# Reordering VectorE's queue in the layer 0 units of a two-layer cross-attention kernel

### What does this kernel compute?

```python
# layer 0 (head size 32)
qn, kn, vn = layer_norm(x), layer_norm(ctx), layer_norm(ctx)      # shared gain and shift
Q, K, V = qn @ wq + bq, kn @ wk + bk, vn @ wv + bv
attn = softmax(einsum('bqhd,bkhd->bhqk', Q, K) / sqrt(32))
x = x + einsum('bhqk,bkhd->bqhd', attn, V) @ wo + bo
x = x + gelu(layer_norm2(x) @ w1 + b1) @ w2 + b2
# layer 1 (head size 64)
attn = softmax(einsum('bqhd,bkhd->bhqk', (x @ Wq) / sqrt(64), ctx @ Wk) - 0.5)
out = layer_norm(einsum('bhqk,bkhd->bqhd', attn, ctx @ Wv) @ Wfc + x) * gamma + beta
```

### What does the change do?

In layer 0 alone: the copy `place_max` comes ahead of `k_lo` in slots 4 and 10 (the low half of K, which both have in the same slot). The evacuations of projections 10 and 13 (two of V's tiles), done in slots 15 and 21 by ScalarE and VectorE, are done in slots 16 and 22, which puts them behind `place_max`. The fifth context tile is turned, and copied, in slot 19 and not 18.

```diff
         self.evac[-1] = self.evac[-1] + self.proj[-1][-1:]
+        if layer == 0:
+            for a in (10, 13):
+                self.evac[at[a] + 1].remove(a)
+                self.evac[at[a] + 2].append(a)
 ...
-        self.ctx = {2: 0, 5: 1, 8: 2, 12: 3, 18: 4, 20: 5} if layer == 0 else {}
+        self.ctx = {2: 0, 5: 1, 8: 2, 12: 3, 19: 4, 20: 5} if layer == 0 else {}
 ...
-                    if layer == 0 and proj and j in sl.k_lo:
-                        k_lo(s, sl.k_lo[j])
                     if outs and j == sl.out_t:
                         out_copy(s, par, b - 2 if layer == 0 else b - 1)
 ...
                         if g == NG - 1 and proj:
                             place_max(s, ("max", g), par, 0)
+                    if layer == 0 and proj and j in sl.k_lo:
+                        k_lo(s, sl.k_lo[j])
                     if t == PV_T + HG - 1:
```

### What does the profiler show before the change?

The page is one execution under the profiler, slowest core; times in us unless marked ns, Lnnn a source line. Parts: engine busy times, 40 slices in busy tenths (PEclk is TensorE's granted clock), DMA queues, the critical chain, the costliest instruction groups (busy, mean ns, idle before and its releaser), DMA issues.

```text
span 1502.4 us, 31432 instructions
## 1 busy us (share of the span) xinstructions
PE 1383.5 (92%) x12804; PEld 873.3 (58%) x12804; DVE 883.9 (59%) x1567; ACT 685.1 (46%) x1319; POOL 458.2 (30%) x504
## 2 busy tenths in 40 slices
PE   5889899999998659999899999999999999999996
PEld 2445566666665435545455666666666666666654
DVE  5857788778777656713444445555545455545564
ACT  3445566666655444512124444444444444444431
POOL 3303556666566752020001112121111121211222
PEclk9989999999999878999999999999999999999999
DMA  7416434343354006123342423234243221433320
GB/s 204 122 46 160 118 96 124 111 142 87 111 154 110 15 22 212 57 92 115 140 112 61 108 43 67 77 69 108 61 108 69 79 64 43 108 68 89 97 73 31
DMA packets 120188, 141.73 MB, mean 94 GB/s; under 512 B 51821, under 2 KB 94317, under 8 KB 117997
## 3 DMA queue, kind: packets, MB, share of 16 engines
q1 hardware_dynamic: 120045, 139.74, 34.2%
HBM read 63.52 MB, written 22.18 MB: 57 GB/s over the span
## 4 chain that ended last, share of the span: by engine, by line
PE 45%; DVE 3%; issue 1%; ACT 1%; POOL 0%; POOLq 0%; ACTq 0%; DVEq 0%
PE attn_p_proj L1049 16%; PE attn_p_proj L1044 14%; PE attn_p_max L1069 3%; PE attn_p_sc L1249 2%; PE attn_p_sc L1100 2%; PE attn_p_sc L1099 2%; PE attn_p_pv L1128 1%; PE attn_p_proj L1189 1%; PE attn_p_pv L1127 1%; PE attn_p_pv L1129 1%; DVE attn_nmax L1566 1%; PE attn_p_max L1189 1%; DVE attn_knat L1599 1%; ACT attn_probs L1359 1%; ACT attn_knat L1388 0%
## 5 line engine op out<-in xcount | busy, mean ns | idle before, releaser
L1566 DVE TENSOR_REDUCE attn_nmax<-attn_p_max 100x1 f32<-100x722 f32 x256 | 231.8, 905 | 155.0 <-PE attn_p_max L1069 152.5
L763 POOL TENSOR_TENSOR attn_probs<-kernel_w_first,attn_probs 128x400 f16<-128x400 f32 x96 | 90.8, 945 | 672.1 <-ACT attn_probs L1359 672.1
L1049 PE MATMUL attn_p_proj<-kv_w_v,attn_ctxT 128*128 128x512 f16 (+1 forms) x1152 | 264.3, 379 | 0.0
L763 POOL TENSOR_TENSOR attn_probs<-attn_p,attn_probs 128x400 f16<-128x400 f32 x192 | 204.6, 1072 | 177.8 <-ACT attn_probs L1359 177.1
L1349 ACT ACTIVATE kernel_w_first<-attn_p_sc,attn_score_bias 128x400 f32<-128x400 f32 x192 | 113.7, 592 | 307.7 <-PE attn_p_sc L1100 307.7
L1044 PE MATMUL attn_p_proj<-attn_ctxT,kv_w_k 128*128 128x361 f16 x1536 | 249.1, 317 | 4.1 <-DVE attn_knat L1599 3.5
L1044 PEld LDWEIGHTS attn_p_proj<-attn_ctxT,kv_w_k 128*128 128x128 f16 x1536 | 144.5, 97 | 88.7 <-DVE attn_knat L1599 9.7
L1349 ACT ACTIVATE attn_p<-attn_p_sc 128x400 f32<-128x400 f32 x192 | 96.5, 503 | 173.4 <-PE attn_p_sc L1096 167.6
L1049 PEld LDWEIGHTS attn_p_proj<-kv_w_v,attn_ctxT 128*128 128x128 f16 (+1 forms) x1152 | 110.4, 101 | 111.0
L1049 PE MATMUL attn_p_proj<-l_w_v,attn_ctxT 128*128 128x512 f16 (+1 forms) x576 | 133.6, 382 | 2.9 <-DVE attn_vbuf L1605 2.6
L1044 PE MATMUL attn_p_proj<-attn_ctxT,kernel_w_first 128*128 128x361 f16 x768 | 131.5, 323 | 3.7 <-DVE attn_kscaled L1595 3.7
(11 more groups left out here) (232 smaller groups left out, 2586.0 us busy)
## 6 DMA issues: line engine op xcount, KB each, us to landing
kv_w<-attn_knat SPq DMA_DIRECT2D x128, 180.5 KB, 3.4
attn_kstack<-attn_knat SPq DMA_DIRECT2D x192, 90.2 KB, 2.2
ctx_turned<-attn_ctxT SPq DMA_DIRECT2D x8, 1444.0 KB, 7.9
attn_ctxT<-ctx_turned SPq DMA_DIRECT2D x8, 1444.0 KB, 7.6
attn_kstack_b<-attn_knat SPq DMA_DIRECT2D x64, 180.5 KB, 3.6
attn_c<-in_ctx_dram SPq DMA_DIRECT2D x38, 256.0 KB, 2.9
kv_w_v<-in_L_xattn_w_dram SPq DMA_DIRECT2D x7, 1024.0 KB, 5.5
q_parts<-attn_probs SPq DMA_DIRECT2D x16, 200.0 KB, 2.4
```

Of the source, the lines that this page charges most:

```text
L763: eng.tensor_tensor(probs[:r, g % 2, 1, t, :HG * SQ], p32[:r, t % 3, :], probs[:r, g % 2, 0, t, :HG * SQ], ALU.subtract).then_inc(p_lo_mad ...
L1049: last = pe.matmul(bank[:r, :], ctxT[:, cpar, ca, k, P * t:P * t + r], w_v[:, wa, k, c0:c0 + E], **flags)
L1566: dve.tensor_reduce(nmax[:SQ, hh:hh + 1], p_max[:SQ, :, :HALF], AX.XY, ALU.max, negate=True).then_inc(max_made, 1)
```

### How long did it take before?

| | us |
|---|---|
| median of 3 runs | 1502.9 (1500.69 to 1503.42) |
| the profiled execution's own time | 1504.26 |
| its span | 1502.4 |
| TensorE busy in the span | 1383.5 (92%) |
| VectorE busy | 883.9 (59%) |
| ScalarE busy | 685.1 (46%) |
| GpSimd busy | 458.2 (30%) |
| TensorE busy in 54.0 us of layer 0 (269 to 323 us) | 51.20 |
| VectorE busy in the same 54.0 us | 43.85 |
| ScalarE busy in the same 54.0 us | 35.14 |

### What did the forecast say?

TensorE was taken to set the pace in layer 0's units, VectorE close behind. 1502.9 us plus 12 (7 x 2 x 0.85), nothing in sum from the second part, less something for first and last units: 1513 us, range 1502 to 1520.

### Did it help?

New time over old: 1.0058, so slower.

The changed kernel takes 1513.16 us (median of 4 runs, 1511.17 to 1514.16) against 1502.93 us before (1500.69 to 1503.42): ratio 1.0058, 95% interval 1.0032 to 1.0085. It is slower by about 10.2 us. The profiled execution's span grew from 1502.4 to 1512.4 us.

What follows compares the result with a forecast made beforehand.

Steps and rivals of the forecast that it cites:

- 0.85 us on each place: Slots 7 and 13 of a layer 0 unit: TensorE waits about 0.85 us in each for a maximum some 0.9 us later.
- 0.06 us of slack: Slot 13: the maxima matmul starts at 307.99 us, the maximum of slot 12 it needs ends at 307.93.
- the slip: Slot 18: low half and maximum come about 0.7 us later, behind the evacuation moved to slot 16, which waits for ScalarE.
- that group of slots: Slots 16 to 19: most of the gain returns as a wait in slot 19; +0.3 us a unit.
- the next: Slot 22, where the copy comes earlier: -0.25 us a unit, so nothing in sum with the +0.3 us.
- seven equal units of 1.7 us: Layer 0: seven units with two places of 0.85 us each, 12 us more.
- The other side: Layer 0: VectorE absorbs the shifted low halves, 11.2 us of waits go, 1492 us; faster by over 0.2% had chance 0.13.
- both groups of waits: TensorE's waits for the placed maxima, 6.3 us, and for a context tile's low half, 4.9 us; 11.2 us together.

### Why was the prediction right, and where it was not?

**The main cause.** The kernel became slower by 10.2 us because, in two slots of each unit (one batch in layer 0, about 53 us), VectorE now idles 1.2 us ahead of the copy of the turned maxima and does the low half of K (0.97 us) only behind it, which makes the next maxima late, for which TensorE waits. This costs 2.0 us a unit; the other two parts of the change give 0.25 us of it back. It was predicted that placing the maxima ahead of K's low half gains nothing, since the copy can't start before the turn (TensorE's transposing matmul) of the maxima ends, and costs the length of the low half, since VectorE first idles and then pays it. This is what happened. VectorE idles 1.21 us ahead of the copy, the copy starts as the turn ends, as it did before, and TensorE waits 1.03 us for a maximum in slot 13 where no wait is recorded before, and 1.02 us in slot 7. With this order alone the kernel took 1519.3 us, 16.2 us above the 1503.2 of the kernel before, and a unit took 54.94 us instead of 52.93 (its profiled execution also lost 1.67 us in each of two steps whose granted clock fell to 0.89 from slot 16 to 22). With the same order but two 0.87 us statistics of VectorE moved into its idle time, a unit took 53.24 us. The prediction had put 0.85 us on each place: a maximum 0.9 us later, less 0.06 us of slack. They cost 1.0 us. The maximum came 1.01 us later after the turn's end (5.07 instead of 4.06 us), and the 0.06 us were no slack: after the change, too, the matmul that waited started 0.05 us behind the end of the maximum (312.42 to 312.47), so that this is the hand-over itself.

**The V evacuations and the later turn.** It was predicted that the waits of 6.3 us for the placed maxima and 4.9 us for the context tile's low half would go, and that most of this would come back as a wait for the maximum of slot 18, because the moved evacuation waits for ScalarE and the low half and the maximum behind it slip by about 0.7 us. The waits went to 0.3 us and nothing, and 1.42 us a unit stand in slot 19. The size of the slip was wrong for the maximum: the low half starts 0.70 us later after the turn in slot 16, the maximum ends only 0.22 us later, and TensorE comes to it 1.93 us earlier. The parts of the sum, +0.3 us for that group of slots and -0.25 us for the next, measured -0.02 (14.51 against 14.53 us from slot 16 to 22) and -0.23: -0.25 us a unit where nothing was forecast. With these two parts alone the kernel took 1501.8 us, not measurably different from 1503.2 (ratio 0.9986, 0.9967 to 1.0005). The Trainium skill, "Trainium Architecture — The Big Picture", section "Inside one NeuronCore", says that each engine has its own instruction stream and that engines synchronize only through semaphores. By that, an instruction that waits early in VectorE's stream can hold up what stands behind it, and the trace agrees for the low half right behind the evacuation's wait of 1.08 us: it starts 2.38 us after the turn instead of 1.68.

**The sum.** 12 us were predicted from seven equal units of 1.7 us. With 1502.9 that is 1514.9; the 1513 came by taking off about 2 us for the first and last units, for which nothing was worked out. The measured 1513.16 us is closer than these parts deserve, and that is luck. Steps 2 to 6 gave 1.72 to 1.76 us each, 8.7 us in all. Step 1 gave nothing, and step 7, where there is no next batch to prepare, lost about 0.5 us by waits: its wait in slot 7 grew from 1.36 to 2.12 us, and slot 13 cost nothing. The sum also had no term for the clock: 1.7 us came from a stretch late in step 7 whose granted clock was 0.91 after and 1.00 before, with 13.86 us of busy TensorE instead of 12.19 for the same matmuls. That this comes from the change is not shown: with the evacuations and the turn alone, where the time did not change, the stretch ran at 0.83.

**The other side.** The 1492 us that would have come if VectorE absorbed the shifted low halves and both groups of waits went in full needed slack on VectorE in slots 5, 6, 11 and 12, and the waits of 1.0 us in slots 7 and 13 show that there was none. They also needed the maximum of slot 18 to come earlier, as TensorE did.

### What carries over to other kernels?

Before a wait is moved ahead of useful work in an engine's queue, look when its releaser ends: if the waiting instruction already starts the moment it is released, the work in front of it was free filling, and moving it behind adds its full length to the chain, unless the engine has slack further on, as in slot 13 of step 7. An engine that is busy for 80% of the time can still be without slack for ten instructions in a row, and it is the chain between two hand-overs that counts, not the share. When a reordering removes a wait on one line, add up the waits of all lines in the same stretch; here 11 us vanished from two lines and 22 us appeared on a third, some 10 of them by the order of the copy and the low half (slots 7 and 13 of steps 2 to 6) and some 8 by the evacuations and the later turn (slots 19 and 1), which gave back most of what they had removed.

### What did the runs show of the hardware that was not expected?

Short idle times can be followed by a lower clock, and the stretch then costs more than the idle time itself. In the run with the evacuations alone TensorE had been at full clock (1.00 from 316.0 to 320.5 us), was busy for 2.40 of these 4.5 us with 1.83 us of idle time in one piece at the end, and then ran twelve matmuls in 4.44 us instead of 2.75 at a granted clock of 0.61; from 325.5 us on it was 1.00 again. With the order changed and the statistics moved, the drop came after no single idle time above 0.82 us: 4.30 us busy of 5.9, then a stretch at 0.57:

```profile
366.00:371.90 5.90, 4.30 (x64) 2.92 (x62) 4.30 (x9) 3.94 (x9) 3.42 (x7) 1.00 0.60 151
372.40:376.30 3.90, 3.90 (x14) 1.50 (x12) 3.09 (x5) 1.45 (x3) 2.50 (x3) 0.57 0.02 7
```

The same idle times, 0.31 + 0.48 + 0.82 us, stood in every unit of the profiled execution of the kernel before without such a drop between 161 and 485 us, as in this line of it (again 4.30 us busy of 5.9, and full clock behind it), and in this run the drop followed them in steps 5 and 6 and not in steps 2 to 4.

```profile
313.65:319.55 5.90, 4.30 (x64) 2.91 (x62) 4.30 (x9) 3.93 (x9) 3.43 (x7) 1.00 0.73 189
```

Five other executions of the kernel before, of 1507.8 to 1513.6 us, had a lower mean clock (0.968 to 0.971, the others 0.973 to 0.976), so drops may not be foreign to it; none of these was traced. Each drop cost about 1.7 us. What decides when one comes was not isolated here. The Trainium skill, "TensorE: Matmul & The Clock Gate", section "A second HAM failure mode: psum-queue depth-cycling", describes a kernel in which TensorE's micro-idle times between groups of matmuls make the clock go back and forth between its two levels; the drops seen here agree with that (1.00, then 0.61 or 0.57, then 1.00 again).
